# First experts and head projection as one program, and an unrolled start of the batch attention

## The chip, the cores and the metric

The kernel runs on one core of a Trainium2 chip. Its engines each run a queue of their own: TensorE (PE in the profile; PEld is its weight load), VectorE (DVE), ScalarE (ACT), GpSimd (POOL) and SyncE (SP, which issues DMAs here). They meet by semaphores. The metric is the device time of one execution in microseconds (us), the median of the runs; lower is better.

## The reference, cut to what matters

`x` is 16 sequences of 512 tokens with 128 features, that is 8192 tokens.

```python
x = L0_attn_x                                    # (16, 512, 128)
x = x + 0.5 * ffn0(layernorm(x))                 # routed experts: 40, top 6
x = x + attn0(layernorm(x))                      # 16 heads of 8
x = x + 0.5 * ffn0(layernorm(x))                 # the same experts again
x = x + 0.5 * ffn1(layernorm(x))                 # dense, hidden 384
x = x + attn1(layernorm(x))                      # one head of 128
x = x + 0.5 * ffn1(layernorm(x))

def attn0(x):
    Q = (x @ Wq.T + bq).reshape(B, S, H, dk)     # K and V likewise
    scores = einsum('bqhd,bkhd->hbqk', Q, K)
    attn = softmax(scores, axis=1)               # over the batch
    heads = einsum('hbqk,bkhd->bqhd', attn, V).reshape(B, S, dm)
    return heads @ Wo.T + bo
```

## The kernel before

x lies in SBUF as `xT`, 128 features by 8192 tokens, and is worked on in 16 tiles of 512 tokens. The kernel is a row of programs, each of them a block with one function per engine; between two programs all engines meet, and GpSimd clears the semaphores. The programs are: load, `first_experts` (names `moea_`), `head_projection` (`heads_in_`), `batch_attention` (`heads_`), `head_output` (`heads_out_`) and `late_stages` (`late_`, everything behind the first attention). Nothing is scheduled by a planner: each engine's order is the order in which the code is written, and tables of numbers such as `FAR`, `NEAR` and `ROUTE` say at which of a tile's 16 units a small step stands.

`Norm` does the layer norm of a tile: copy in (ScalarE, L296), four transposes (TensorE, L306), statistics and aggregate (VectorE, L319, L326), deviation (GpSimd, L331 and L334), rows (subtract the mean, multiply; L351 on ScalarE or L360 on VectorE), transposes back (L372), the cut in full and high (ScalarE, L381, L383) and the low part (L389 on VectorE, L397 on GpSimd). A product of float32 values is three products of such parts (`three_passes`, L262 to L264).

`Experts` runs 16 units a tile: gate and up product of unit u, the down product of unit u - 4 (`LAG`), on ScalarE silu and the cut of h (L634), on VectorE the multiplications (L766, L771), on GpSimd the low part of h (L709). `h_high` and `h_low` have `HOLD` = 8 buffers. While it runs a tile it prepares the norm of the next two (`prepare_next`); the first experts stop that at the last tile, the late ones (`followed`) go on for the dense stage behind them.

`head_projection` has a tile loop of its own. For q and k it makes the product, then splits product plus bias into three bfloat16 parts: ScalarE writes product plus bias (L1136) and its first part (L1142), VectorE the rest (L1179) and second part (L1183), GpSimd the third (L1161), SyncE stores them (L1120). v is added with its bias into `xT` (L1192), for which the whole x is first saved to DRAM in one transfer (L1112). The norm runs two tiles ahead, with its rows on VectorE.

`batch_attention` runs 64 steps, four for each of 16 heads. TensorE makes 8 units of scores a step (L1359), VectorE takes their largest over the batch (L1423), TensorE subtracts it (L1369), ScalarE takes exponentials (L1472), VectorE adds up (L1430), GpSimd multiplies (L1499) and TensorE makes the heads (L1382). The buffers turn by threes, so the loop (L1340) has three steps in its body.

## Time and profile before

| | us |
|---|---|
| median of 3 runs | 3072.08 |
| lowest, highest | 3069.92, 3072.99 |
| the profiled execution | 3072.81 |
| its span in the trace | 3071.0 |
| granted TensorE clock, mean | 0.972 |

The rows further down are from the one profiled execution. A row of the timeline has the start in us, the duration in us, the engine, the line of the code, the operation with its output and inputs, how many were merged (xN), and in brackets how long the engine was idle before it and what released it. Starts count from the beginning of the span. The granted clock is a share of TensorE's full 2.4 GHz.

### The profile page before, as it was taken

What the parts mean: (1) busy time and instruction counts of PE and PEld (TensorE: products, weight loads), DVE (VectorE), ACT (ScalarE), POOL (GpSimd) and SP (SyncE); (2) the same over time, 40 slices, a digit from 0 to 9 for tenths busy, and PEclk for the clock granted to TensorE, in tenths of its full rate; (3) what the DMA queues carried; (4) which work ended last, traced back from release to release, by engine and by line L of the source; (5) the groups of instructions that cost most, each with busy time, mean ns of one, the idle gap of its engine ahead of it and who ended that gap; (6) DMA issues with size and microseconds to landing.
All of it is one profiled execution on the core that took longest, in us unless ns stands there. A gap on an engine that the chain in (4) does not pass through costs nothing. (4 is left out here: it accounts for less than half of the span.)

```text
span 3071.0 us, 77897 instructions
## 1 busy us (share of the span) xinstructions
PE 2635.5 (86%) x25776; PEld 2026.8 (66%) x25776; DVE 2524.7 (82%) x4228; ACT 1876.2 (61%) x3247; POOL 2164.3 (70%) x1419
## 2 busy tenths in 40 slices
PE   5999999976677777777777777499999999999998
PEld 3777777754455555555555555277777777777776
DVE  5777777768899999999999999377777776777776
ACT  4666666645456666565666656266666666666665
POOL 3666666646799999999999999556666666751256
PEclk9999999988899999999999999789999999999999
DMA  3000000025111111111111111200000000000001
GB/s 115 1 1 0 0 0 0 1 86 133 41 36 36 33 33 32 31 35 31 31 32 33 31 31 28 112 1 1 0 0 0 0 0 1 0 1 1 0 18 38
DMA packets 85574, 77.02 MB, mean 25 GB/s; under 512 B 62832, under 2 KB 71408, under 8 KB 83952
## 3 DMA queue, kind: packets, MB, share of 16 engines
q1 hardware_dynamic: 83360, 71.35, 8.3%
q10 hardware_dynamic: 2128, 4.62, 0.4%
q8 instruction: 42, 0.69, 0.1%
q14 instruction: 44, 0.36, 0.0%
HBM read 50.76 MB, written 25.17 MB: 25 GB/s over the span
## 5 line engine op out<-in xcount | busy, mean ns | idle before, releaser
L1499 POOL TENSOR_TENSOR heads_e<-heads_e,heads_inverse 128x2048 f32<-128x2048 f32 x256 | 1049.1, 4104 | 96.0 <-ACT heads_inverse L1464 92.3
L1472 ACT ACTIVATE heads_e<-heads_score 128x1024 f32<-128x1024 f32 x512 | 511.2, 1024 | 385.2 <-PE heads_score L1369 371.4
L1423 DVE TENSOR_REDUCE heads_top<-heads_score 128x64 fp32r<-128x1024 f32 x512 | 601.9, 1220 | 11.4 <-PE heads_score L1359 11.4
L1430 DVE TENSOR_REDUCE heads_total<-heads_e 128x128 f32<-128x2048 f32 x256 | 583.9, 2281 | 0.0
L709 POOL TENSOR_TENSOR late_h_low<-late_h,late_h_high 128x512 fp32r<-128x512 f32 x256 | 330.2, 1290 | 210.9 <-ACT late_h_high L634 210.4
L1369 PE MATMUL heads_score<-heads_top,heads_minus 128*128 128x512 f32 x1024 | 365.4, 450 | 132.0 <-DVE heads_top L1423 126.1
L709 POOL TENSOR_TENSOR moea_h_low<-moea_h,moea_h_high 128x512 fp32r<-128x512 f32 x256 | 330.3, 1290 | 208.7 <-ACT moea_h_high L634 208.0
L1382 PE MATMUL heads_heads<-heads_e,heads_values 128*32 128x128 f32 x8192 | 290.9, 281 | 114.5 <-ACT heads_heads_out L1454 112.4
L1369 PEld LDWEIGHTS heads_score<-heads_top,heads_minus 128*128 128x128 f32 x1024 | 160.9, 191 | 284.2 <-DVE heads_top L1423 265.1
L1359 PEld LDWEIGHTS heads_score<-heads_queries,heads_keys 128*128 128x128 bf16 x8192 | 266.8, 100 | 112.7 <-issue 75.3
L1359 PE MATMUL heads_score<-heads_queries,heads_keys 128*128 128x64 bf16 x8192 | 304.9, 196 | 32.3 <-DMA heads_queries<-thirds_q 18.4
L1382 PEld LDWEIGHTS heads_heads<-heads_e,heads_values 128*32 128x32 f32 x8192 | 220.7, 109 | 131.8 <-issue 83.8
L766 DVE TENSOR_TENSOR late_up<-late_up,late_share 128x512 f32<-128x512 f32 x256 | 178.9, 699 | 105.7 <-PE late_up L264 92.6
L766 DVE TENSOR_TENSOR moea_up<-moea_up,moea_share 128x512 f32<-128x512 f32 x256 | 178.9, 699 | 103.6 <-PE moea_up L264 92.2
L673 ACT ACTIVATE moea_gated<-moea_gate 128x512 f32<-128x512 f32 x256 | 153.3, 599 | 176.5 <-PE moea_gate L264 176.1
L673 ACT ACTIVATE late_gated<-late_gate 128x512 f32<-128x512 f32 x256 | 153.5, 600 | 176.0 <-PE late_gate L264 175.7
L771 DVE TENSOR_TENSOR moea_h<-moea_up,moea_gated 128x512 f32<-128x512 f32 x256 | 177.1, 692 | 39.7 <-ACT moea_gated L673 29.8
L771 DVE TENSOR_TENSOR late_h<-late_up,late_gated 128x512 f32<-128x512 f32 x256 | 177.1, 692 | 39.0 <-ACT late_gated L673 29.2
L634 ACT ACTIVATE moea_h_high<-moea_h 128x512 fp32r<-128x512 f32 x256 | 159.9, 625 | 2.5 <-DVE moea_h L771 2.5
L634 ACT ACTIVATE late_h_high<-late_h 128x512 fp32r<-128x512 f32 x256 | 160.0, 625 | 1.5 <-DVE late_h L771 1.5
L957 POOL TENSOR_TENSOR late_h_low<-late_h,late_h_high 128x512 fp32r<-128x512 f32 x96 | 123.5, 1288 | 41.7 <-ACT late_h_high L909 41.4
L1461 ACT ACTIVATE heads_log<-heads_total 128x128 f32<-128x128 f32 x256 | 79.6, 311 | 66.6 <-DVE heads_total L1430 66.3
(269 smaller groups left out, 6067.8 us busy)
## 6 DMA issues: line engine op xcount, KB each, us to landing
heads_keys<-thirds_k SPq DMA_DIRECT2D x512, 32.0 KB
heads_queries<-thirds_q SPq DMA_DIRECT2D x512, 32.0 KB
thirds_q<-heads_in_thirdsq SPq DMA_DIRECT2D x48, 128.0 KB, 2.3
thirds_k<-heads_in_thirdsk SPq DMA_DIRECT2D x48, 128.0 KB, 2.3
xT<-in_xT SPq DMA_DIRECT2D x16, 256.0 KB, 2.7
x_kept<-xT SPq DMA_DIRECT2D x1, 4096.0 KB, 13.3
heads_kept<-heads_heads_out SPq DMA_DIRECT2D x256, 16.0 KB
heads_out_heads<-heads_kept SPq DMA_DIRECT2D x4, 1024.0 KB, 14.1
```

The source lines that it names most:

```text
L634: self.nc.scalar.activation(sh.h_high[u % sh.HOLD][:, :], sh.h[u % sh.KEEP][:, :], ACT.Copy).then_inc(sh.high_done, 1)
L673: nc.scalar.activation(sh.gated[u % sh.KEEP][:, :], sh.gate[u % 2][:, :], ACT.Silu).then_inc(sh.silu_done, 1)
L709: nc.gpsimd.tensor_tensor(sh.h_low[u % sh.HOLD][:, :], sh.h[u % sh.KEEP][:, :], sh.h_high[u % sh.HOLD][:, :], ALU.subtract).then_inc(sh.lo ...
L766: nc.vector.tensor_tensor(bank_of[:, :], bank_of[:, :], sh.share[parity][:, :], ALU.mult).then_inc(self.shared_done, 1)
L771: nc.vector.tensor_tensor(sh.h[u % sh.KEEP][:, :], bank_of[:, :], sh.gated[u % sh.KEEP][:, :], ALU.mult).then_inc(sh.h_done, 1)
L1359: part = nc.tensor.matmul(score[slot][:, b * HALF:(b + 1) * HALF], keys[:, c, b * P:(b + 1) * P], queries[:, r, b * P + half * HALF:b * P ...
L1369: part = nc.tensor.matmul(score[slot][:, bank * 512:(bank + 1) * 512], minus[:, :], top[half][:, :].unsqueeze(1).broadcast_to([P, 8, HALF] ...
L1382: part = nc.tensor.matmul(heads_bank[32 * g:32 * g + 32, j * P:(j + 1) * P], values[:, c, b, :], e[c][:, b // 2, :, b % 2], start=(c == 0 ...
L1423: nc.vector.tensor_reduce(top[half][:, :], score[slot][:, :].rearrange("p (b q) -> p q b", b=BATCH), AX.X, ALU.max).then_inc(top_done, 1)
L1430: nc.vector.tensor_reduce(total[slot % 2][:, :], e[slot][:, :, :, :].rearrange("p a q t -> p q a t"), AX.XY, ALU.add).then_inc(summed, 1)
L1472: nc.scalar.activation(e[c][:, :, half * HALF:(half + 1) * HALF, :], score[slot][:, :].rearrange("p (a t q) -> p a q t", a=BATCH // 2, t=2 ...
L1499: nc.gpsimd.tensor_tensor(e[piece][:, :, :, :], e[piece][:, :, :, :], inverse[piece % 2][:, :].unsqueeze(1).unsqueeze(3).broadcast_to([P, ...
```

## The change

There are four parts.

- `first_experts` and `head_projection` go, and `early_stages` comes: one program that runs `Experts` (now `followed`, so that it prepares the norm of the first two tiles of the heads) and then a new class `Heads` on the same banks and buffers. `Heads` has the norm three tiles ahead (copy, transposes, statistics and deviation) and its rows on ScalarE; the transposes use two banks in turn, `rstd` and `shift_by` have two buffers. The last down products of the experts stand between the heads' first products. ScalarE no longer writes product plus bias: VectorE forms the rest from the bank in one operation with the bias. x is saved tile by tile, behind each addition.
- `over_tiles_far` is the tile loop of `Heads`: 2 tiles, five passes of 2, then 4.
- `HOLD` is 6 instead of 8, with the table `H_SLOTS` for which buffer a unit uses; the waits of ScalarE's cut follow (also in `Dense`).
- `batch_attention` runs 7 steps ahead of its loop, 18 passes of three, and 3 steps behind, where it had 3, 20 passes, and 1.

```diff
+def over_tiles_far(eng, body):
+    body(0, 0)
+    body(1, 1)
+    with eng.Fori(1, TILES // 2 - 2) as i:
+        body(i * 2, 0)
+        body(i * 2 + 1, 1)
+    for t in range(TILES - 4, TILES):
+        body(t, t % 2)
...
+H_SLOTS = (0, 1, 2, 3, 4, 5) + (0, 1, 2, 3, 4) * 2
...
-    HOLD = 8
+    HOLD = 6
...
         act.wait_ge(sh.h_done, n + 1)
-        wait(act, sh.down_done, n - sh.HOLD + 1)
+        wait(act, sh.down_done, n - distance(H_SLOTS, u) + 1)
...
+class Heads:
+    def __init__(self, nc, k, m, sh, before):
+        self.product, self.v_bank = (sh.gate, sh.up[0:2]), sh.up[2]
+        self.turned, self.rest = (sh.bank, sh.y), sh.gated[2:4]
...
+    def scalar(self, act):
...
+        def tile(t, parity):
+            first(t, 0, parity)
+            if not beyond(t, 3):
+                copy_in(t + 3)
+            if not beyond(t, 1):
+                wait(act, self.v_done, t)
+                norm.cut_high(act, TILES + t + 1, 1 - parity, sh.route)
+            first(t, 1, parity)
+            if not beyond(t, 2):
+                norm.norm_rows_act(act, TILES + t + 2, parity, self.turned[parity])
+
+        self.before.last_high(act)
+        copy_in(2)
+        over_tiles_far(act, tile)
...
+    def gpsimd(self, pool):
...
+        def tile(t, parity):
+            third(t, 0, parity)
+            third(t, 1, parity)
+            if not beyond(t, 3):
+                deviation(t + 3, 1 - parity)
+
+        def deviation(t, parity):
+            pool.wait_ge(norm.normed, TILES + t - 1)
+            norm.deviation(pool, TILES + t, parity)
+            norm.offset(pool, TILES + t, parity)
...
+    def vector(self, dve):
...
+        def second(t, x, parity):
+            dve.wait_ge(self.first_done[x], t + 1)
+            wait(dve, self.third_done[x], t)
+            nc.vector.scalar_tensor_tensor(
+                self.rest[x][:, :], self.product[x][parity][:, :], k.biases[:, x:x + 1],
+                self.thirds[x][parity][:, 0, :], ALU.add,
+                ALU.subtract).then_inc(self.rest_done[x], 1)
+            dve.wait_ge(self.rest_done[x], t + 1)
+            nc.vector.tensor_copy(self.thirds[x][parity][:, 1, :],
+                                  self.rest[x][:, :]).then_inc(self.second_done[x], 1)
...
+        def moments(t, parity):
+            dve.wait_ge(norm.offset_done, TILES + t)
+            norm.moments(dve, TILES + t, self.turned[parity])
+            norm.aggregate(dve, TILES + t)
...
+    def tensor(self, pe):
...
+            project(t, 0, parity)
+            if is_first(t):
+                for i in range(1, before.LAG):
+                    before.last_down(pe, i)
+                pe.wait_ge(sh.h_done, TILES * SLICES)
+                pe.wait_ge(before.share_copied, TILES)
+            if not beyond(t, 1):
+                norm.turn_back(pe, TILES + t + 1, 1 - parity, sh.route)
+            project(t, 1, parity)
+            wait(pe, self.v_added, t)
...
+                norm.turn(pe, TILES + t + 3, True, self.turned[1 - parity])
+
+        before.last_down(pe, 0)
+        pe.wait_ge(norm.normed, TILES + 2)
+        norm.turn(pe, TILES + 2, True, self.turned[0])
+        over_tiles_far(pe, tile)
...
+            experts.tensor(pe)
+            heads.tensor(pe)
...
         def over_steps(eng, body):
 
-            for r in range(3):
-                body(r, r)
-            with eng.Fori(1, STEPS // 3) as i:
-                for r in range(3):
-                    body(i * 3 + r, r)
-            body(STEPS - 1, 0)
+            for s in range(7):
+                body(s, s % 3)
+            with eng.Fori(2, STEPS // 3 - 1) as i:
+                for r in range(1, 4):
+                    body(i * 3 + r, r % 3)
+            for s in range(STEPS - 3, STEPS):
+                body(s, s % 3)
```

The join on TensorE, before: the last down product of the experts, the two branches between the programs, and the first work of the heads.

```order
L262 MATMUL moea_y<-moea_h_high,wd_low 128x512
L263 MATMUL moea_y<-moea_h_low,wd_high 128x512
L264 MATMUL moea_y<-moea_h_high,wd_high 128x512
L850 UNCONDITIONAL_BRANCH
L1203 UNCONDITIONAL_BRANCH
L306 MATMUL heads_in_bank<-ident,heads_in_xs 128x128 x8
L372 MATMUL heads_in_back<-ident,heads_in_rows 128x128 x4
L262 MATMUL heads_in_q<-heads_in_high,proj_low 128x512
```

The same place now: the first of the four last down products, the turn of tile 2, the first product of the heads (into the bank that was the gate's), and then the other three, of which the first rows are shown.

```order
L275 MATMUL early_y<-early_h_high,wd_high 128x512
L320 MATMUL early_bank<-ident,early_xs 128x128 x4
L273 MATMUL early_gate<-early_high,proj_low 128x512
L274 MATMUL early_gate<-early_low,proj_high 128x512
L275 MATMUL early_gate<-early_high,proj_high 128x512
L273 MATMUL early_y<-early_h_high,wd_low 128x512
```

The branches are gone, and the forward and back turns of the first two tiles stand further up, in the experts' last tiles.

One tile of the heads on VectorE, before, in the loop:

```order
L319 BN_STATS heads_in_stats<-heads_in_bank 128x6 x4
L326 BN_AGGR heads_in_mv<-heads_in_stats 128x2 x4
L1176 REGISTER_ALU
L1179 TENSOR_TENSOR heads_in_restq<-heads_in_biasedq,heads_in_thirdsq 128x512
L1183 CAST heads_in_thirdsq<-heads_in_restq 128x512
L389 TENSOR_TENSOR heads_in_low<-heads_in_full,heads_in_high 128x512
L360 TENSOR_SCALAR heads_in_rows<-heads_in_bank,heads_in_mv,heads_in_rstd 128x128 x4
L1179 TENSOR_TENSOR heads_in_restk<-heads_in_biasedk,heads_in_thirdsk 128x512
L1183 CAST heads_in_thirdsk<-heads_in_restk 128x512
L1192 ISA
L1192 TENSOR_TENSOR xT<-heads_in_v,bv_row 128x512
```

And now (the rests lie in `early_gated`, the product of q in `early_gate`, that of k in `early_up`):

```order
L1174 SCALAR_TENSOR_TENSOR early_gated<-early_gate,biases,early_heads_thirdsq 128x512
L1179 CAST early_heads_thirdsq<-early_gated 128x512
L406 TENSOR_TENSOR early_low<-early_full,early_high 128x512
L1174 SCALAR_TENSOR_TENSOR early_gated<-early_up,biases,early_heads_thirdsk 128x512
L1179 CAST early_heads_thirdsk<-early_gated 128x512
L1190 REGISTER_ALU
L1192 ISA
L1192 TENSOR_TENSOR xT<-early_up,bv_row 128x512
L330 REGISTER_ALU
L334 BN_STATS early_stats<-early_bank 128x6 x4
L341 BN_AGGR early_mv<-early_stats 128x2 x4
```

The rows have left VectorE, and the statistics stand at the end of the tile, for the tile three ahead instead of two.

One tile of the heads on GpSimd, before and then now: the thirds come ahead of the deviation, and two operations for the offset follow it.

```order
L331 TENSOR_TENSOR heads_in_var<-heads_in_mv,eps 128x4
L334 TENSOR_TENSOR heads_in_rstd<-heads_in_var,minus_half 128x4
L1160 REGISTER_ALU
L1161 TENSOR_TENSOR heads_in_thirdsq<-heads_in_restq,heads_in_thirdsq 128x512
L1161 TENSOR_TENSOR heads_in_thirdsk<-heads_in_restk,heads_in_thirdsk 128x512
```

```order
L1150 TENSOR_TENSOR early_heads_thirdsq<-early_gated,early_heads_thirdsq 128x512
L1150 TENSOR_TENSOR early_heads_thirdsk<-early_gated,early_heads_thirdsk 128x512
L1161 REGISTER_ALU
L345 REGISTER_ALU
L346 TENSOR_TENSOR early_var<-early_mv,eps 128x4
L349 TENSOR_TENSOR early_rstd<-early_var,minus_half 128x4
L354 TENSOR_TENSOR early_minus_mean<-early_mv,minus_one 128x4
L358 TENSOR_TENSOR early_shift_by<-early_minus_mean,early_rstd 128x4
```

Behind the whole stage GpSimd now clears 54 semaphores; before it cleared 37 behind the experts and 32 behind the heads.

## Rows read from the trace of the kernel before

**Rows 1.** Busy time by stretch: window, its length, busy us (operations) by engine, clock, DMA, GB/s.

```profile
core 0: us, PE busy (x) PEld busy (x) DVE busy (x) ACT busy (x) POOL busy (x), PEclk, DMA share, GB/s
25.00:643.80 618.80, 602.45 (x2754) 476.47 (x2755) 459.61 (x1085) 395.29 (x702) 394.04 (x398) 1.00 0.02 7
...
664.40:764.60 100.20, 66.79 (x340) 51.55 (x340) 90.04 (x263) 62.19 (x107) 61.64 (x60) 0.89 0.49 120
...
780.00:1928.00 1148.00, 890.75 (x17266) 642.06 (x17263) 1139.63 (x768) 691.51 (x1083) 1053.21 (x317) 0.98 0.12 32
...
1984.00:3071.00 1087.00, 1042.61 (x5200) 835.66 (x5200) 799.15 (x2056) 700.89 (x1321) 614.47 (x613) 0.98 0.01 4
```

**Rows 2.** Timeline at the join of experts and heads, TensorE and ScalarE.

```profile
643.38 0.39 PE L264 MATMUL moea_up<-moea_high,wu_high 128*128 128x512 f32 x1
...
643.60 0.62 ACT L634 ACTIVATE moea_h_high<-moea_h 128x512 fp32r<-128x512 f32 x1
...
664.39 0.77 PE L262 MATMUL heads_in_q<-heads_in_high,proj_low 128*128 128x512 f32 x1 [4.07 <-DVE heads_in_low L389]
```

**Rows 3.** Timeline of VectorE in one tile of the head projection.

```profile
668.20 0.66 DVE L1179 TENSOR_TENSOR heads_in_restq<-heads_in_biasedq,heads_in_thirdsq 128x512 f32<-128x512 f32 x1
...
669.23 0.69 DVE L389 TENSOR_TENSOR heads_in_low<-heads_in_full,heads_in_high 128x512 fp32r<-128x512 f32 x1
670.22 1.37 DVE L360 TENSOR_SCALAR heads_in_rows<-heads_in_bank,heads_in_mv,heads_in_rstd 128x128 f32<-128x128 f32 x4 [0.30 <-POOL heads_in_rstd L334]
671.50 0.68 DVE L1179 TENSOR_TENSOR heads_in_restk<-heads_in_biasedk,heads_in_thirdsk 128x512 f32<-128x512 f32 x1
...
673.16 0.88 DVE L319 BATCH_NORM_STATS2 heads_in_stats<-heads_in_bank 128x6 f32<-128x128 f32 x4
...
674.44 0.66 DVE L1179 TENSOR_TENSOR heads_in_restq<-heads_in_biasedq,heads_in_thirdsq 128x512 f32<-128x512 f32 x1
```

**Rows 4.** GpSimd: timeline of the next tile; offset operation of the experts (min/median/max ns).

```profile
674.61 0.55 POOL L331 TENSOR_TENSOR heads_in_var<-heads_in_mv,eps 128x4 f32<-128x4 f32 x1 [0.72 <-DVE heads_in_mv L326]
675.24 1.19 POOL L334 TENSOR_TENSOR heads_in_rstd<-heads_in_var,minus_half 128x4 f32<-128x4 f32 x1
...
L339 POOL TENSOR_TENSOR moea_minus_mean<-moea_mv,minus_one x16: 198/202/203, 29.9 to 572.5; 128x4 f32<-128x4 f32 x16
```

**Rows 5.** Timeline of the last tiles of the heads and the next program's start.

```profile
756.73 1.65 DVE L1179 TENSOR_TENSOR heads_in_restk<-heads_in_biasedk,heads_in_thirdsk 128x512 f32<-128x512 f32 x1
...
763.23 0.68 DVE L1192 TENSOR_TENSOR xT<-heads_in_v,bv_row 128x512 f32<-128x512 f32 x1
...
763.39 1.15 POOL L1161 TENSOR_TENSOR heads_in_thirdsk<-heads_in_restk,heads_in_thirdsk 128x512 bf16<-128x512 f32 x1 [1.09 <-DVE heads_in_thirdsk L1183]
...
764.57 2.05 SPq L1120 DMA_DIRECT2D thirds_k<-heads_in_thirdsk  x3
771.67 2.73 SPq L1277 DMA_DIRECT2D heads_keys<-thirds_k  x8
```

**Rows 6.** Timeline of TensorE: a turn at its lower and at its full clock.

```profile
666.66 1.06 PE L372 MATMUL heads_in_back<-ident,heads_in_rows 128*128 128x128 f32 x4
...
671.73 0.63 PE L306 MATMUL heads_in_bank<-ident,heads_in_xs 128*128 128x128 f32 x4 [0.73 <-DVE heads_in_rows L360]
```

**Rows 7.** Timeline of ScalarE: four rows in the experts' first tile.

```profile
30.41 1.50 ACT L351 ACTIVATE moea_rows<-moea_bank,moea_shift_by,moea_rstd 128x128 f32<-128x128 f32 x4 [4.51 <-POOL moea_shift_by L343]
```

**Rows 8.** The line of the head output's addition, min/median/max ns.

```profile
L1574 DVE SCALAR_TENSOR_TENSOR xT<-heads_out_y,biases,xT x16: 750/751/753, 1956.2 to 1982.1; 128x512 f32 x12, 128x512 f32<-128x512 f32 x4
```

**Rows 9.** DMA issues: out, in, count, KB each, median us from issue to landing.

```profile
thirds_q<-heads_in_thirdsq SPq DMA_DIRECT2D x48, 128.0 KB, 2.3
```

**Rows 10.** Batch attention: VectorE's waits (us, times, longest), one of them, a stretch around it.

```profile
DVE heads_top L1423 <- PE heads_score L1359: 11.4, 11, 3.1
...
1251.11 2.36 DVE L1423 TENSOR_REDUCE heads_top<-heads_score 128x64 fp32r<-128x1024 f32 x2 [0.71 <-PE heads_score L1359]
...
1394.48 2.36 DVE L1423 TENSOR_REDUCE heads_top<-heads_score 128x64 fp32r<-128x1024 f32 x2 [0.73 <-PE heads_score L1359]
...
1248.00:1252.00 4.00, 4.00 (x55) 2.98 (x48) 3.29 (x3) 2.43 (x4) 2.82 (x1) 0.57 0.08 15
```

More of the change, by code:

```diff
@@ L297, in copy_in, with turn @@
                                   ACT.Copy).then_inc(self.x_copied, 1)
-    def turn(self, pe, t, apart=False):
+    def turn(self, pe, t, apart=False, bank=None):
         pe.wait_ge(self.x_copied, t + 1)
-        if self.own_back or apart:
+        if bank is not None:
+            wait(pe, self.normed, t - 1)
+        elif self.own_back or apart:
             wait(pe, self.normed, t)
@@ L641, in prepare @@
             if s == "copy":
-                if self.source is not None:
+                if self.source is not None and not beyond(t, 0):
                     act.wait_ge(self.x_loaded, (t + 1) * 16)
@@ L1091, in head_projection, with early_stages @@
+def early_stages(nc, k, prefix, source):
     with ExitStack() as ctx:
         m = Memory(nc, ctx, prefix)
-        norm = Norm(nc, k, m, m.ps("bank"), m.ps("back"), 2)
-        product = [[m.ps(f"{x}{i}") for i in range(2)] for x in "qk"]
-        v_bank = m.ps("v")
-        biased = [m.sb(f"biased{x}", [P, TILE], F32) for x in "qk"]
-        rest = [m.sb(f"rest{x}", [P, TILE], F32) for x in "qk"]
-        thirds = [[m.sb(f"thirds{x}{i}", [P, 3, TILE], BF16) for i in range(2)] for x in "qk"]
@@ L1128, in _ @@
+            heads.sync(sync)
         @block.scalar
         def _(act):
-            def tile(t, parity):
-                if in_tiles(t, 2):
-                    norm.copy_in(act, t + 2)
-                for x in range(2):
-                    act.wait_ge(qk_done[x], t + 1)
-                    wait(act, rest_done[x], t)
-                    nc.scalar.activation(biased[x][:, :], product[x][parity][:, :], ACT.Identity,
-                                         bias=k.biases[:, x:x + 1]).then_inc(full_done[x], 1)
-                    if isinstance(t, int):
-                        wait(act, stored[x][parity], 48 * (t // 2))
-                    else:
-                        act.wait_ge(stored[x][parity], (t - parity) * 24)
-                    nc.scalar.activation(thirds[x][parity][:, 0, :], product[x][parity][:, :],
-                                         ACT.Identity,
-                                         bias=k.biases[:, x:x + 1]).then_inc(first_done[x], 1)
-                    if x == 0 and not is_last(t):
-                        wait(act, v_done, t)
-                        norm.cut_high(act, t + 1, 1 - parity)
@@ L1149, in _ @@
-            norm.copy_in(act, 0)
-            norm.copy_in(act, 1)
-            norm.cut_high(act, 0, 0)
-            over_tiles(act, tile)
+            experts.scalar(act)
+            heads.scalar(act)
         @block.gpsimd
         def _(pool):
-            def tile(t, parity):
-                if in_tiles(t, 2):
-                    norm.deviation(pool, t + 2)
-                for x in range(2):
-                    pool.wait_ge(second_done[x], t + 1)
-                    nc.gpsimd.tensor_tensor(thirds[x][parity][:, 2, :], rest[x][:, :],
-                                            thirds[x][parity][:, 1, :],
-                                            ALU.subtract).then_inc(third_done[x], 1)
@@ L1196, in _ @@
-            for t in range(2):
-                norm.moments(dve, t)
-                norm.aggregate(dve, t)
-                norm.norm_rows(dve, t, t)
-            norm.cut_low(dve, 0, 0)
-            over_tiles(dve, tile)
+            experts.vector(dve)
+            heads.vector(dve)
         @block.tensor
         def _(pe):
-            def tile(t, parity):
-                pe.wait_ge(norm.n_copied, t + 1)
-                pe.wait_ge(norm.n_high, t + 1)
-                pe.wait_ge(norm.n_low, t + 1)
-                for x in range(2):
-                    wait(pe, first_done[x], t - 1)
-                    wait(pe, full_done[x], t - 1)
-                    three_passes(nc, product[x][parity][:, :], k.proj_part(x),
-                                 (norm.high[parity][:, :], norm.low[parity][:, :])
-                                 ).then_inc(qk_done[x], 1)
-                    if x == 0 and in_tiles(t, 2):
-                        norm.turn(pe, t + 2)
-                    if x == 0 and not is_last(t):
-                        norm.turn_back(pe, t + 1, 1 - parity)
-                wait(pe, v_added, t)
-                for c in range(CH):
-                    part = nc.tensor.matmul(v_bank[:, c * P:(c + 1) * P],
-                                            norm.full[parity][:, c * P:(c + 1) * P],
-                                            k.wv_full[:, 0:P], start=True, stop=True)
-                part.then_inc(v_done, 1)
```

238 lines of the change are left out of this document (129 added, 109 removed).

## The prediction

> **What bounds the kernel now.** I read the busy time by stretches first [rows 1], to see which engine sets each stage. The first experts (to 643.8 us) and all that follows 1984 us belong to TensorE: busy 602.45 of 618.80 us and 1042.61 of 1087.00 us. The batch attention (780 to 1928 us) belongs to VectorE, busy 1139.63 of 1148.00 us. Between experts and batch attention lie 136 us in which the work is small and the engines hand it to each other. The change works there, so I read the timeline of that part in order of time.
>
> At the join [rows 2] the experts' last up product ends at 643.38 + 0.39 = 643.77 us, and the first product of the heads starts at 664.39. The 20.6 us between hold the last down products, the last addition, the end of a program and the start of the next, and then a copy, transposes, statistics, rows, transposes, cuts, each waiting for the one before.
>
> Inside the head projection [rows 3] a tile repeats every 674.44 - 668.20 = 6.24 us. VectorE's operations stand end to start but for 0.30 us in which it waits for GpSimd: VectorE is the bound. The four row normalisations take from 670.22 to 671.50, 1.28 us. TensorE is busy 66.79 us of the 100.20 and ScalarE 62.19, 4.2 and 3.9 us a tile [rows 1].
>
> At the end [rows 5] VectorE's last addition into x ends at 763.91, GpSimd's last third at 764.54, SyncE's last issues at 766.62, and the next program's first instruction stands at 771.67: 7.8 us behind VectorE.
>
> **The change part by part**, against the profiled execution's 3072.81 us (span 3071.0). I count from the end of the last up product, 643.77, to the end of VectorE's last addition, 763.91: 120.1 us before.
>
> 1. *More in the experts.* They now prepare the first two tiles of the head projection within their own last two tiles. TensorE is the bound there and gets two groups of four transposes forward and one back, 0.63 us each at full clock [rows 6]: **+1.9**. The share of ScalarE, VectorE and GpSimd in it is covered, as each is busy 394 to 460 of 618.80 us [rows 1]; without that cover it would be some 3 us more.
>
> 2. *The first tile.* No program ends now, and products of the heads stand behind those of the experts. I follow the chain from the end of up. ScalarE's cut of the last h but one ends at 644.22, 0.45 us in [rows 2]; it then has four rows (1.50) [rows 7], the last cut (0.62) and a copy in (0.63 by the same kind): 3.2. TensorE turns that copy (0.63) and makes the first product, two starts of 0.22 (602.45 us over 2754 matrix operations) [rows 1] and 0.39: 4.7. It finishes three down products, nine operations, 2.1: 6.8; turns tile 1 back: 7.4; ScalarE cuts it in two passes: 8.6; VectorE does the low part 0.69, rest and cast 1.1, addition 0.68, statistics and aggregate 1.28 [rows 3, 5]: 12.3, and 0.3 for the semaphores: **12.6** from the end of up to the end of VectorE's first tile. All of it lies on the path; the down products hide only VectorE's own rest of q.
>
> 3. *Twelve full tiles.* VectorE loses the rows (1.28) and the wait for them (0.30). Its rest is now one operation from the bank with a bias where a subtraction in SBUF stood: nearest row 0.751 us [rows 8] against 0.66 to 0.68 [rows 3], 0.14 more for two. So 6.24 - 1.58 + 0.14 = **4.8 us** is the lower bound. ScalarE gives up two passes with bias and takes the rows: 3.9 - 1.2 + 1.5 = 4.2, covered. SyncE needs 2 x 2.05 us [rows 5], covered but near. GpSimd has two thirds of 1.15 [rows 5], the deviation's 0.55 + 1.19 and now two offset operations, 0.20 each where they were alone and 0.55 if they wait as the deviation does [rows 4]: 4.4 to 5.2 us with handovers. It takes the deviation of tile t + 3 when VectorE's tile t has ended, ahead of the next thirds. From there runs a second chain: deviation and offset 2.0 to 2.8, rows 1.5, then first cut of q and a copy 1.2, cut in two 1.1, and the low part of that tile is due one tile and 1.1 us after the start of the chain, so a tile must have 4.8 to 5.6 us. Besides, GpSimd's thirds now begin in the middle of VectorE's tile and meet a cast; such a meeting made a subtraction 1.65 us instead of 0.68 [rows 5]. I take **5.4 us**, near the long end of the chain, since the 0.55 row is from this very stage; 6.24 is the upper bound if nothing comes of it. 12 x 5.4 = **64.8**.
>
> The Trainium skill (SBUF — State Buffer, Who interferes with whom) calls the port pair of VectorE and GpSimd the only contention among engines, and an exclusive lock. The trace agrees with 1.65 against 0.68 us. By that rule a rest that reads the bank would take no part in it, and the tile would go to its floor of 4.8 us, 12 x 0.6 = 7 us below my sum; that case is within the last rival.
>
> 4. *The last three tiles* have no statistics: VectorE 3.5 us, SyncE 4.1 us, so SyncE sets them: **12.3**.
>
> 5. *The end* keeps its 7.8 us, and clears 54 semaphores where it cleared 32. Between SyncE's last issue and the next start stood 5.05 us, of which 2.3 for the landing [rows 9]; 2.75 us over 32 gives at most 0.09 each, 1.9 us for 22 more, and nothing at the least. I take the middle, **+1.0**.
>
> 6. *Saving x.* One transfer of 4 MB at the start of the heads becomes sixteen, each behind its addition in the experts, where the DMA share is 0.02 [rows 1]: hidden there. Uncovered only the last would cost its landing, about 2.3 us.
>
> 7. *Six buffers of h for eight.* A cut now waits for the down product five or six units back. TensorE does that of four units back within the unit itself, so the one five back is a whole unit old, nine operations, 2.0 us. **0**, here and in the late part; a wait there would cost 256 times.
>
> 8. *Batch attention.* The same 64 steps in the same order, seven ahead of the loop and three behind. VectorE's waits in the stage are 11.4 us in 11, 3.1 the longest [rows 10]; two belong to the start, the other nine are of 0.5 to 0.8 us, 6 us in all. One stands at 1251.11 in a stretch where the granted clock was 0.57, and the next like it 143 us later, while the loop turned every 53.5 us. They follow the clock, not the loop. So the unrolling has at most 6 us to win and, as far as this trace goes, nothing to lose: **0**, 3 us to either side.
>
> Sum: 1.9 + 12.6 + 64.8 + 12.3 = 91.6, 28.5 less than 120.1; less 1.0 makes 27.5. 3072.81 - 27.5 = 3045.3. The profiled execution is 0.73 above the median of the runs, so **3044.6 us**.
>
> **The rivals.** *A tile of the heads is no shorter* (15 in 100). For it: if a cast meets a third in every tile at 0.97 us each, or TensorE works at its lower level of 1.2 GHz, where a turn took 1.06 against 0.63 us [rows 6]; its 4.2 us a tile would then be about 6.7 and bind. Against: it mostly had its full clock with less work a tile (0.89 in the stage). With 6.25 to 7.3 us a tile: 3055 to 3067.
>
> *Slower* (8 in 100). TensorE's code for the batch attention now has a long straight stretch, and its loop stands elsewhere. If each of 18 turns made it wait for instructions, at a price like the 2.3 us of a small landing less the few tenths it can give, 2.0 us, that is 36 us: 3081. It decides from (27.5 + 6) / 18 = 1.9 us a turn. Against: before, the loop turned 20 times and VectorE never waited there.
>
> The Trainium skill (Runtime: NRT & Kernel Launch, Instruction fetch mechanics) says that a taken branch to code outside the fetched window stalls. The trace of before shows no such stall in this loop, and by the rule the answer could differ where the loop lies otherwise in the code.
>
> *More than forecast* (9 in 100). The tile at its floor (12 x 0.6 = 7 us) and the clock's falls gone from the batch attention (6 us): 3031 to 3037.
>
> **How the numbers follow.** The forecast, a tile of 4.8 to 6.0 us, has 68 in 100: 3037 to 3052. With parts of the first and last rival the range is 3035 to 3062. A measurement of this kernel can tell about 0.2%, 6 us, from no change. Faster by more 0.88; within 0.04, the upper end of the first rival; slower 0.08.
>
> **What would show it.** No program start between experts and heads; the first product of the heads within 5 us of the last up product; VectorE's tile near 5.4 us, with waits where the cut or the cast stands; the next program at about 744 us instead of 771.67; VectorE's waits in the batch attention near 11 us; the part behind it unchanged. A tile over 6.2 us, or waits every 53.5 us in the batch attention, would prove me wrong.

## The result, and the profile after

| | before | after |
|---|---|---|
| median, us | 3072.18 | 3046.48 |
| lowest, highest | 3069.92, 3072.99 | 3044.48, 3050.96 |
| profiled execution, us | 3072.81 | 3044.48 |
| its span | 3071.0 | 3042.7 |
| granted clock, mean | 0.972 | 0.975 |

The ratio is 0.9913, with a 95% interval of 0.9902 to 0.9925. Forecast were 3044.6 us, 3035 to 3062. The span is 28.3 us shorter. Busy time by stretch, after (columns as in [rows 1]):

```profile
core 0: us, PE busy (x) PEld busy (x) DVE busy (x) ACT busy (x) POOL busy (x), PEclk, DMA share, GB/s
25.00:643.80 618.80, 601.28 (x2764) 475.81 (x2765) 461.27 (x1101) 398.37 (x709) 397.02 (x403) 1.00 0.04 13
650.00:735.00 85.00, 60.88 (x341) 48.22 (x339) 80.20 (x204) 61.69 (x131) 61.84 (x88) 0.94 0.64 141
760.00:1900.00 1140.00, 884.60 (x17212) 638.31 (x17210) 1134.29 (x764) 688.67 (x1080) 1052.09 (x317) 0.98 0.13 32
```

The owners are those of before: TensorE in the experts, VectorE in the heads and the batch attention. Saving x raised the DMA share in the experts from 0.02 to 0.04.

The join after, in order of time, against [rows 2]:

```profile
643.84 0.40 PE L275 MATMUL early_up<-early_high,wu_high 128*128 128x512 f32 x1
...
648.37 0.63 PE L320 MATMUL early_bank<-ident,early_xs 128*128 128x128 f32 x4 [2.74 <-issue]
648.75 0.48 PE L273 MATMUL early_gate<-early_high,proj_low 128*128 128x512 f32 x1
...
657.06 0.72 DVE L1174 SCALAR_TENSOR_TENSOR early_gated<-early_gate,biases,early_heads_thirdsq 128x512 f32<-128x512 f32 x1
```

Up (the experts' last up product) ends at 644.24; the first product of the heads starts 4.5 us later, where it was 20.6. The last row is the start of VectorE's second tile: its first ended 12.8 us behind up.

One tile of VectorE in the loop, against [rows 3]:

```profile
684.47 0.75 DVE L1174 SCALAR_TENSOR_TENSOR early_gated<-early_gate,biases,early_heads_thirdsq 128x512 f32<-128x512 f32 x1 [0.17 <-issue]
685.25 0.43 DVE L1179 CAST early_heads_thirdsq<-early_gated 128x512 bf16<-128x512 f32 x1
685.60 0.68 DVE L406 TENSOR_TENSOR early_low<-early_full,early_high 128x512 fp32r<-128x512 f32 x1
686.20 0.74 DVE L1174 SCALAR_TENSOR_TENSOR early_gated<-early_up,biases,early_heads_thirdsk 128x512 f32<-128x512 f32 x1
686.98 1.20 DVE L1179 CAST early_heads_thirdsk<-early_gated 128x512 bf16<-128x512 f32 x1
688.10 0.68 DVE L1192 TENSOR_TENSOR xT<-early_up,bv_row 128x512 f32 x1
688.70 0.88 DVE L334 BATCH_NORM_STATS2 early_stats<-early_y 128x6 f32<-128x128 f32 x4
689.68 0.38 DVE L341 BATCH_NORM_AGGREGATE early_mv<-early_stats 128x2 f32<-128x6 f32 x4
689.98 0.72 DVE L1174 SCALAR_TENSOR_TENSOR early_gated<-early_gate,biases,early_heads_thirdsq 128x512 f32<-128x512 f32 x1
```

and GpSimd in it, against [rows 4]:

```profile
684.65 1.07 POOL L349 TENSOR_TENSOR early_rstd<-early_var,minus_half 128x4 f32<-128x4 f32 x1
685.63 0.71 POOL L354 TENSOR_TENSOR early_minus_mean<-early_mv,minus_one 128x4 f32<-128x4 f32 x1
...
686.74 1.16 POOL L1150 TENSOR_TENSOR early_heads_thirdsq<-early_gated,early_heads_thirdsq 128x512 bf16<-128x512 f32 x1
688.26 1.16 POOL L1150 TENSOR_TENSOR early_heads_thirdsk<-early_gated,early_heads_thirdsk 128x512 bf16<-128x512 f32 x1 [0.36 <-DVE early_heads_thirdsk L1179]
```

VectorE waits for nobody; the tile is 5.51 us. The cast of q takes 0.43 us, the same cast of k 1.20: it starts at 686.98, while GpSimd writes the third of q (686.74 to 687.90).

The end of the heads, against [rows 5]:

```profile
734.62 0.68 DVE L1192 TENSOR_TENSOR xT<-early_up,bv_row 128x512 f32<-128x512 f32 x1
...
736.49 2.04 SPq L1103 DMA_DIRECT2D thirds_k<-early_heads_thirdsk  x3
745.12 5.21 POOL L1557 MEMSET heads_queries<- 64x6144 bf16 x1 [9.20 <-POOLq L140]
```

The next program starts 9.8 us behind VectorE's last addition, where it was 7.8. VectorE's waits in the batch attention, against [rows 10]:

```profile
DVE heads_top L1475 <- PE heads_score L1411: 11.1, 11, 3.1
```

The same size as before. Read alone, this row says that the unrolling did nothing. That reading is wrong, as the first experiments show.

### The profile page after: what moved, and what is told of

It reads as the page before. It is cut to its first block and busy times, and to the rows that moved or that the text cites. A ratio compares the mean times of both kernels' runs of the same rounds, so it can differ in the third digit from the quotient of the medians.

```text
span 3042.7 us, 77696 instructions
## 1 busy us (share of the span) xinstructions
PE 2620.5 (86%) x25776; PEld 2019.7 (66%) x25776; DVE 2512.3 (83%) x4163; ACT 1878.5 (62%) x3279; POOL 2168.0 (71%) x1452
## 5 line engine op out<-in xcount | busy, mean ns | idle before, releaser
L1475 DVE TENSOR_REDUCE heads_top<-heads_score 128x64 fp32r<-128x1024 f32 x512 | 599.9, 1212 | 11.1 <-PE heads_score L1411 11.1
L727 POOL TENSOR_TENSOR early_h_low<-early_h,early_h_high 128x512 fp32r<-128x512 f32 x256 | 330.7, 1292 | 205.4 <-ACT early_h_high L652 205.2
L1411 PEld LDWEIGHTS heads_score<-heads_queries,heads_keys 128*128 128x128 bf16 x8192 | 266.7, 100 | 113.7 <-issue 75.1
L784 DVE TENSOR_TENSOR early_up<-early_up,early_share 128x512 f32<-128x512 f32 x256 | 178.8, 699 | 99.9 <-PE early_up L275 87.8
L691 ACT ACTIVATE early_gated<-early_gate 128x512 f32<-128x512 f32 x256 | 153.2, 599 | 170.0 <-PE early_gate L275 169.8
L789 DVE TENSOR_TENSOR early_h<-early_up,early_gated 128x512 f32<-128x512 f32 x256 | 177.0, 692 | 42.0 <-ACT early_gated L691 32.2
L652 ACT ACTIVATE early_h_high<-early_h 128x512 fp32r<-128x512 f32 x256 | 160.0, 625 | 1.9 <-DVE early_h L789 1.8
```

What stands on the lines that cost most here:

```text
L652: self.nc.scalar.activation(sh.h_high[H_SLOTS[u]][:, :], sh.h[u % sh.KEEP][:, :], ACT.Copy).then_inc(sh.high_done, 1)
L691: nc.scalar.activation(sh.gated[u % sh.KEEP][:, :], sh.gate[u % 2][:, :], ACT.Silu).then_inc(sh.silu_done, 1)
L727: nc.gpsimd.tensor_tensor(sh.h_low[H_SLOTS[u]][:, :], sh.h[u % sh.KEEP][:, :], sh.h_high[H_SLOTS[u]][:, :], ALU.subtract).then_inc(sh.low_ ...
L784: nc.vector.tensor_tensor(bank_of[:, :], bank_of[:, :], sh.share[parity][:, :], ALU.mult).then_inc(self.shared_done, 1)
L789: nc.vector.tensor_tensor(sh.h[u % sh.KEEP][:, :], bank_of[:, :], sh.gated[u % sh.KEEP][:, :], ALU.mult).then_inc(sh.h_done, 1)
L1411: part = nc.tensor.matmul(score[slot][:, b * HALF:(b + 1) * HALF], keys[:, c, b * P:(b + 1) * P], queries[:, r, b * P + half * HALF:b * P ...
```

## The experiments

Each run stands beside runs of the kernel before on the same chip, whose median there was 3073.6 to 3075.6 us. So variants are compared by their ratios to it. The changed kernel itself (e12) gave 0.9915. The 95% interval of such a ratio is some 0.17% to either side, 5 us (0.1% in e4 and e8, 0.24% in e6); what is smaller is read from the traces.

### Where the loop of the batch attention lies in TensorE's code

**e1**: the changed kernel with the old loop.

```diff
-            for s in range(7):
-                body(s, s % 3)
-            with eng.Fori(2, STEPS // 3 - 1) as i:
-                for r in range(1, 4):
-                    body(i * 3 + r, r % 3)
-            for s in range(STEPS - 3, STEPS):
-                body(s, s % 3)
+            for r in range(3):
+                body(r, r)
+            with eng.Fori(1, STEPS // 3) as i:
+                for r in range(3):
+                    body(i * 3 + r, r)
+            body(STEPS - 1, 0)
```

> The changed kernel, with the batch attention's loop as it was before: 3 steps ahead, 20 passes of three, 1 behind. My theory (the unrolling is worth nothing, its few waits follow the clock): the changed kernel's 3046.5 us within 3 us, VectorE's waits in the stage near 11 us as in both kernels. Rival (the unrolling costs or gains by the instructions that each turn must fetch): a difference of over 6 us, with waits that recur with the loop. A second thing to read: in the changed kernel the late experts gain 0.1 us a tile, some 1.3 us over 16 tiles. If that hangs on where the late loops lie in the code, it changes here.

Measured: 3101.7 us, ratio 1.0082 (1.0066 to 1.0099): slower than before, and by the ratios 51 us slower than the changed kernel. The wait row of VectorE, then TensorE and VectorE at a jump back of the loop, then a window behind it:

```profile
DVE heads_top L1474 <- PE heads_score L1410: 60.6, 18, 5.3
```

```profile
921.71 1.12 PE L1433 MATMUL heads_heads<-heads_e,heads_values 128*32 128x128 f32 x32 [1.77 <-ACT heads_heads_out L1505]
927.15 2.07 PE L1420 MATMUL heads_score<-heads_top,heads_minus 128*128 128x512 f32 x4 [4.33 <-issue]
...
930.14 2.35 DVE L1474 TENSOR_REDUCE heads_top<-heads_score 128x64 fp32r<-128x1024 f32 x2 [5.28 <-PE heads_score L1410]
```

```profile
927.00:931.00 4.00, 3.85 (x40) 3.05 (x44) 0.86 (x1) 2.40 (x4) 0.00 (x0) 0.50 0.26 70
```

TensorE stands still for 4.33 us and waits for nothing that the profile names (`issue`), where the order has the loop's jump back between these two groups. Behind it the granted clock is 0.50, its 1.2 GHz level, and VectorE loses 5.28 us. Ten such stalls lie in the stage, of 4.06 to 4.33 us. In this kernel the new form of the loop is worth 51 us against the old one. The reason that I gave for its 0 is gone.

**e5**: e1 with 32 idle transposes ahead of the first scores, on TensorE. **e6**: the kernel before with 37 of them.

```diff
+            for _ in range(32):
+                nc.tensor.transpose(score[2][:, 0:P], k.ident[:, :], k.ident[:, :])
             pe.wait_ge(minus_set, 1)
```

> The kernel of e1 (the changed one with the old loop of the batch attention, 3102 us), and 32 idle transposes of the identity on TensorE ahead of its first scores, 64 instructions with the weight loads, which no result uses. In e1 TensorE stands still for 4.3 us in about every second turn of that loop, ten times, and the profile names nothing that it waits for. My theory: the stall comes from where the loop's code lies. Its 1309 instructions (weight loads counted) begin 3543 behind the start of TensorE's code in e1, 3469 in the kernel before, 5207 in the changed one, and only the first stalls. 64 instructions further on it is gone: 3049 us, although TensorE has more to do. Rival: the stall belongs to the pair of merged program and a loop of 20 passes (what the waits count, or the state in which the stage before leaves the queues); then the 64 change nothing, 3100 us. The Trainium skill (Runtime: NRT & Kernel Launch, Instruction fetch mechanics) says that instructions come in blocks of 256; by that, the loop lies over one more block if it begins late in one, and 64 are a quarter of a block.

> The kernel before, and 37 idle transposes of the identity on TensorE ahead of the first scores of the batch attention, 74 instructions. The mirror of e5: they put its loop where it lies in e1, 3543 instructions behind the start of TensorE's code. My theory (the place of the loop alone makes the stall): ten stalls of 5.1 us, 3072 + 51 = some 3125 us, with TensorE standing still 4.3 us once in about two turns. Rival (the merged program is needed for it): 3073 to 3077 us, the price of the transposes at most, in a start that waits some 10 us for DMAs and memsets.

Measured: e5 3124.3 us, ratio 1.0160 (1.0143 to 1.0177), a miss: the stalls did not go but came at every one of the 19 jumps back, 2.7 to 3.2 us each. e6 3114.0, ratio 1.0112 (1.0088 to 1.0136), with nine stalls of 4.05 to 4.60. So the merged program isn't needed: 37 idle transposes cost the kernel before 34 us by the ratio, 39 by the medians, and e9 will show that it is not the transposes themselves that cost it. The four runs of e6 go from 3102.9 to 3120.7 us, so the number of stalls probably differs from one execution to the next; the profiled one was the slowest. A stall of e5 and one of e6:

```profile
1038.21 2.07 PE L1420 MATMUL heads_score<-heads_top,heads_minus 128*128 128x512 f32 x4 [2.99 <-issue]
```

```profile
949.84 2.07 PE L1369 MATMUL heads_score<-heads_top,heads_minus 128*128 128x512 f32 x4 [4.28 <-issue]
```

**e9**: e1 with 80 idle transposes, 48 of them at the end of the heads. **e10**: the kernel before with the new loop alone (the diff of e1 the other way round).

> The kernel of e1 again (the changed one with the old loop of the batch attention), now with 80 idle transposes ahead of the loop: 48 at the end of the heads' work on TensorE, 32 ahead of the first scores; 160 instructions. So far the loop ran without a stall where it began 3469 instructions behind the start of TensorE's code (before) and 5207 (changed), stalled in every second turn at 3543 (e1, e6) and in every turn at 3607 (e5). Here it begins at 3703. Theory A (what counts is the place within a block of 256: 141 and 87 are good, 215 and 23 are bad): 3703 is 119 into its block, so there is no stall, 3049 us and up to 5 more for the transposes. Theory B (what counts is how far the loop, or the jump back, lies behind something, and it gets worse with the distance until the whole is unrolled further): TensorE stalls in every turn again, 3110 to 3130 us. The unit of 256 instructions is from the Trainium skill (Runtime: NRT & Kernel Launch, Instruction fetch mechanics).

> The kernel before with the change's loop of the batch attention alone: 7 steps ahead, 18 passes, 3 behind. Its loop begins 5133 instructions behind the start of TensorE's code, 13 into a block of 256, beside 23 in e5, where every turn stalled by about 3 us. Theory A (place within a block): the change's own loop, which does no harm in the merged kernel, stalls here in nearly every turn, 17 times 3 to 4 us, 3125 to 3140 us. Theory B (an unrolled start protects the loop): no stall, 3072 to 3077 us.

Measured: e9 3048.0 us, ratio 0.9916 (0.9900 to 0.9933), no stall; e10 3147.0, ratio 1.0238 (1.0219 to 1.0256), a stall at each of its 17 jumps. VectorE's waits of e9, then of e10 and one of its stalls:

```profile
DVE heads_top L1478 <- PE heads_score L1412: 12.7, 12, 3.7
```

```profile
DVE heads_top L1424 <- PE heads_score L1360: 77.4, 25, 4.3
...
1082.50 2.07 PE L1370 MATMUL heads_score<-heads_top,heads_minus 128*128 128x512 f32 x4 [2.73 <-issue]
```

Theory A named the right outcome both times, though e10 came out 7 us above its 3125 to 3140; theory B was wrong both times. All in one table (the loop is 1309 instructions, each matrix operation with its weight load and without the waits that are instructions of their own; its start is counted in the same way from the order of the code; the stalls are those of the one profiled execution):

| kernel | start | mod 256 | stalls at jumps back | ratio |
|---|---|---|---|---|
| changed | 5207 | 87 | 0 of 17 | 0.9915 |
| e9 | 3703 | 119 | 0 of 19 | 0.9916 |
| before | 3469 | 141 | 0 of 19 | 1 |
| e1 | 3543 | 215 | 10 of 19 | 1.0082 |
| e6 | 3543 | 215 | 9 of 19 | 1.0112 |
| e10 | 5133 | 13 | 17 of 17 | 1.0238 |
| e5 | 3607 | 23 | 19 of 19 | 1.0160 |

The steps ahead of the loop and the distance from the start order nothing here; the place modulo 256 orders all seven kernels. Two things about it stay open. Modulo 512 orders them just as well (87, 119 and 397 without a stall, 471 in half, 13 and 23 in all), and no run tells the two units apart. And the places hang on the count: with the waits that are instructions of their own the loop has 1321, and it starts at 54 (changed and e9), 68 (before), 142 (e6), 150 (e1), 214 (e5) and 228 (e10) of 256. The three groups stay apart and in the same order, but in another part of the block. The Trainium skill (Runtime: NRT & Kernel Launch, Instruction fetch mechanics) says that TensorE holds 2048 instructions, refilled in blocks of 256, and that a taken branch to code outside a window of two blocks stalls. The unit fits the table. The window does not: the kernel before jumps back over 1309 instructions, five blocks, 19 times without a stall. The reading with which I began, that a late start makes the loop lie over one block more, is not borne out: by the count of the table all seven loops lie over six blocks (215 + 1309 = 1524, and six are 1536), and 13 and 23 start early. That the place of the loop decides is shown by the idle transposes, which made the stalls (e6) and took them away (e9); why it does is open, and so are the borders between 23 and 87 and between 141 and 215.

### What a tile of the heads costs

**e2**: VectorE's cast of k behind the addition.

```diff
                 ALU.subtract).then_inc(self.rest_done[x], 1)
+
+        def cast(t, x, parity):
             dve.wait_ge(self.rest_done[x], t + 1)
             nc.vector.tensor_copy(self.thirds[x][parity][:, 1, :],
...
             second(t, 0, parity)
+            cast(t, 0, parity)
...
                                     ALU.add).then_inc(self.v_added, 1)
+            cast(t, 1, parity)
```

> The changed kernel, with VectorE's cast of k put behind its addition into x, in every tile of the heads. In the changed kernel this cast takes 1.03 to 1.22 us where that of q takes 0.43, and it begins while GpSimd writes the third part of q. If the meeting stretches it, it falls to 0.43 here, the addition takes the meeting's place and reads a bank; if the addition is not stretched, a tile falls from 5.4 to 5.5 us to about 4.8, 13 x 0.65 = 8 us, to 3038. Rival 1: the addition (0.68) is stretched in its stead to 1.2 or more, and the time stays at 3046. Rival 2: the chain over GpSimd's deviation and ScalarE's rows sets the tile; then the cast is short, and VectorE waits 0.6 us a tile at the cut of the low part: 3046 as well.

Measured: 3042.9 us, ratio 0.9894 (0.9878 to 0.9911), by the ratios 6 us less than the changed kernel, where 8 were expected; the two intervals overlap, so the trace has to carry it. GpSimd's third of q in one tile, then VectorE there:

```profile
688.13 1.16 POOL L1150 TENSOR_TENSOR early_heads_thirdsq<-early_gated,early_heads_thirdsq 128x512 bf16<-128x512 f32 x1
```

```profile
688.25 0.68 DVE L1195 TENSOR_TENSOR xT<-early_up,bv_row 128x512 f32 x1
688.85 0.72 DVE L1181 CAST early_heads_thirdsk<-early_gated 128x512 bf16<-128x512 f32 x1
...
690.77 0.72 DVE L1174 SCALAR_TENSOR_TENSOR early_gated<-early_gate,biases,early_heads_thirdsq 128x512 f32<-128x512 f32 x1
```

The addition now runs beside the third and keeps its 0.68 us; the cast meets only its end. The twelve tiles take 720.05 - 661.41 = 58.6 us, 4.89 each, where they took 5.48, and VectorE still waits for nobody: the meeting set the tile, not the chain over deviation and rows. That is 7.1 us less; at the end 1.2 come back, as SyncE's last issue now ends 4.5 us behind VectorE's last addition and not 3.2. The Trainium skill (SBUF — State Buffer, Who interferes with whom) says that a VectorE operation with at most one input in SBUF, outside the modes that use two ports, stays out of GpSimd's way, while a cast may enter such a mode and then meet it. The two rows agree: 0.68 for the addition, with one operand in a bank, 1.20 for the cast.

**e3**: the rows back on VectorE (`norm_rows` ahead of the second of k, the four on ScalarE gone).

> The changed kernel, with the four rows of the norm back on VectorE (1.28 us before), between its low part and its rest of k; ScalarE loses them (1.50 us). It undoes the one part on which the term of the twelve tiles rests. My theory: VectorE is the bound, a tile goes from 5.4 to about 6.2 to 6.7 us, 11 to 17 us for 13 tiles: 3057 to 3063. Rival: the tile was short because the offset, the rests from the bank and the norm three tiles ahead took waits out, and VectorE has slack: under 5 us more, 3051 at most.

Measured: 3060.6 us, ratio 0.9954 (0.9936 to 0.9971), 12 us above the changed kernel. The rows take 1.36 us, and the cast of k is back at 0.43, since GpSimd's third now falls on the rows:

```profile
693.92 1.36 DVE L378 TENSOR_SCALAR early_rows<-early_bank,early_mv,early_rstd 128x128 f32<-128x128 f32 x4
...
695.98 0.43 DVE L1178 CAST early_heads_thirdsk<-early_gated 128x512 bf16<-128x512 f32 x1
```

So taking the rows away brought 1.36 us a tile and gave back 0.77 (1.20 - 0.43) at once, as the third slid under the cast. The rest is 0.6, and the tile of e3 is (734.70 - 661.65) / 12 = 6.09 against 5.48. From the experts' last addition to the heads' the traces have 92.2 us in e3 and 83.5 in the changed kernel, 8.8 of the 12; each of the two ratios behind the 12 has 5 us of uncertainty.

### The small terms

**e4**: the kernel before with six buffers of h and their waits. **e8**: the kernel before with two buffers for rstd and shift.

> The kernel before, with six buffers of h instead of eight, the same table of buffers and the waits that follow from it, and nothing else. My theory by the prediction: nothing, 3072.2 within 3 us. In the changed kernel the first experts turned 0.1 us a tile faster than before, 1.1 us by the fourteenth tile, and the late ones likewise. If the six buffers are the cause, both show here, at some 2.5 us in all; if not, the experts' tile is that of before (37.81 us) and the cause is among the two buffers of rstd and shift, or the place in the code.

> The kernel before with two buffers in turn for rstd and for the shift, and nothing else. The experts' tile is 37.81 us in the kernel before and with six buffers of h (e4), and 37.70 in the changed kernel and in e1 to e3. If the two buffers are the cause, it is 37.70 here, and the time falls by some 2.5 us in all (both expert stages and the dense ones); if not, it stays 37.81, 3072 to 3076 us.

Measured: e4 1.0002 (0.9992 to 1.0011), e8 0.9998 (0.9989 to 1.0008), both no change. But the experts' tile shows a difference. The same two additions, before and in e8:

```profile
469.77 0.68 DVE L719 TENSOR_TENSOR xT<-moea_y,xT 128x512 f32 x1
507.56 0.68 DVE L719 TENSOR_TENSOR xT<-moea_y,xT 128x512 f32 x1
```

```profile
468.83 0.68 DVE L719 TENSOR_TENSOR xT<-moea_y,xT 128x512 f32 x1
506.55 0.68 DVE L719 TENSOR_TENSOR xT<-moea_y,xT 128x512 f32 x1
```

37.79 us before and 37.72 in e8; the same tile takes 37.82 in e4 and 37.70 in the changed kernel. From the second tile to the fourteenth it is 37.77 to 37.82 in before and e4, and 37.69 to 37.75 in e8: the two buffers make it, the six do not. By the end of the first experts it is 1.3 us in e8. Its late experts gain as much, but the stages behind them give it back: the late part took as long as before (1086.8 against 1086.7 us), so less came of it than the 2.5 us I expected.

**e7**: the changed kernel with 44 more semaphores.

> The changed kernel with 44 more semaphores in the merged program, which nothing uses, so that GpSimd clears 98 behind it instead of 54. By my term (0.045 us each as the middle, 0.09 at most) the next program starts 2.0 us later behind SyncE's last issue (6.6 us now), 4.0 at most. The row of the changed kernel, where 22 more made 1.5 us, says 0.068 each: 3.0 us. Rival: the clearing is hidden behind the landing of the last DMA, and the 1.5 us come from elsewhere: then nothing.

Measured: ratio 0.9926 (0.9907 to 0.9946). From SyncE's last issue to the next start:

```profile
741.24 2.03 SPq L1103 DMA_DIRECT2D thirds_k<-early_heads_thirdsk  x3
752.99 2.73 SPq L1329 DMA_DIRECT2D heads_keys<-thirds_k  x8
```

9.72 us where it was 6.59: 3.13 for 44, 0.071 us each, all of it ahead of the next program.

**e11**: e2, and four engines clear a quarter of the semaphores each.

```diff
             @clearing.gpsimd
             def _(pool):
-                for semaphore in self.semaphores:
+                for semaphore in self.semaphores[0::4]:
                     pool.sem_clear(semaphore)
...
+            @clearing.vector
+            def _(dve):
+                for semaphore in self.semaphores[1::4]:
+                    dve.sem_clear(semaphore)
...
```

> The changed kernel with the cast of k behind the addition, as in e2 (3043, 5.8 us less than the changed kernel by the ratios), and the semaphores cleared by four engines, a quarter each, where GpSimd cleared all. The clearing costs 0.07 us a semaphore (e7: 3.1 us for 44), so 54 behind the heads cost 3.8, and those behind load, batch attention, head output and the end (10, 21, 12, 56) another 6.9. If the four engines clear beside one another: 2.9 us less behind the heads, 5 us less behind the others, 3035 us in all. Rival (the clears of four engines go through one place, or what is left is the landing of the last DMA): 3041 to 3043, as e2.

```profile
729.32 2.04 SPq L1118 DMA_DIRECT2D thirds_k<-early_heads_thirdsk  x3
735.03 2.99 SPq L1347 DMA_DIRECT2D heads_keys<-thirds_k  x8
```

ScalarE and SyncE have the other two quarters. 3.67 us, 2.9 less, to the tenth what was expected. Measured: 3033.5 us, ratio 0.9866 (0.9849 to 0.9882). It beats both kernels: 13.6 us below the changed one on the same chip. Of them some 6 are the cast (e2), the rest the clearing behind all programs, for which 7.9 were expected.

**e12**: the changed kernel beside e9 to e11.

> The changed kernel itself, beside e9 to e11 on one chip, as the common measure of all variants: 0.991 to 0.992 of the kernel before.

Measured: 3047.2 us, ratio 0.9915 (0.9898 to 0.9931).

## Why the prediction was right, and where it was not

The time came out 1.9 us above the forecast, but by a sum in which one step was wrong and its error did not show.

1. *More in the experts, +1.9.* Up ended 0.47 us later. The two buffers, which I had left out of the sum, gave 1.34 back by then (642.43 in e8 against 643.77), so the added work was 1.8. Counted from the experts' first addition, whose own place differs by up to 4 us between the traces, it is 1.8 as well, and 2.2 in e12. Right.
2. *First tile, 12.6.* 657.06 - 644.24 = 12.8. Right in size, and the chain is the one written down, but for 1.05 us in which ScalarE waits for GpSimd's shift ahead of its four rows, made up for by steps that were shorter. Some of the agreement is luck: in e1, e7 and e9, whose code is the same up to here, the tile took 14.1 to 14.3 us, with TensorE at its lower level (the turn of tile 2 took 1.08 us and not 0.63).
3. *Twelve tiles at 5.4, 64.8.* 722.81 - 657.06 = 65.75, 5.48 each. Right in size, half wrong in cause: I took 5.4 mainly from GpSimd's chain (4.8 to 5.6). e2 ran at 4.89 with the chain as it was. The meeting, which I named second, makes the tile; it falls on the cast, while the rests from the bank kept their 0.72 to 0.75 us. The waits that I expected at the cut or the cast are not there: the cast itself is longer.
4. *Last three, 12.3.* 735.30 - 722.81 = 12.5. Right.
5. *The end, 7.8 and +1.0.* 9.83. The semaphores' share is 22 x 0.071 = 1.6 (e7), in my bounds but above the middle; another 0.5 is that SyncE's issues ended 3.2 us behind VectorE and not 2.7. Mis-sized.
6. *Saving x: hidden.* The rows agree (DMA share 0.04 in the experts); no run took it apart.
7. *Six buffers, 0.* Right (e4).
8. *Batch attention, 0, "as far as this trace goes, nothing to lose".* Here the step failed. The waits of the stage did stay (11.1 against 11.4 us), so the difference of the two kernels was near 0. But not because the unrolling is free: the merged program moves the loop by 74 instructions, which alone costs the kernel before 34 to 39 us (e6) and makes the changed one 51 us slower with the old loop (e1), and the unrolling moves it on to a place that is good again. Alone it costs 73 us (e10). That the two moves cancel was luck, and without it the time would have been outside the range. My slower rival had this mechanism, a loop that "waits for instructions", at 2.0 us a turn and 8 in 100. Measured: some 4 us where every jump stalls ((3124.3 - 3048.0) / 19 = 4.0 in e5 against e9; 73.4 / 17 = 4.3 in e10), and 5.1 a stall in e1 (51 us over 10). The argument against it, that the loop of before never waited, held for its old place only. Of the six places tried three stall; they were not drawn at random, but 8 in 100 looks too small, and nothing in my working told that the new place is a good one. The rule of the Trainium skill (Runtime: NRT & Kernel Launch, Instruction fetch mechanics) that the prediction put beside this rival could not tell one place from another either, as this loop is over five blocks long wherever it starts.

The sum in the traces: 120.14 - 91.06 = 29.1 won between up and VectorE's last addition; 2.1 given back at the end, 0.5 at up; VectorE's first maximum of the scores 26.55 us earlier (753.57 against 780.12). Of the 29.1 the join and the first tile give 17.9 (30.7 before, from 643.77 to 674.44 [rows 2, 3], and 12.8 now), the twelve tiles 9.3 (75.1 before, from 674.44 to 749.52, and 65.75 now), the last three 1.9. The tiles have experiments behind them (e2, e3); no run takes the merging of the programs apart, and its 17.9, the largest share, is read from the two traces.

Batch attention and head output took 1.6 longer, the late part 3.4 less: 28.3. That late part was forecast unchanged. Its experts give 1.3 of the 3.4, as the two buffers did in e8 (1.1). Another 2.4 lie ahead of the late experts' first addition, where TensorE reached its full clock earlier. The first 70 us of the stage, before and after (columns as in [rows 1], the clock is the 0.78 and the 0.85):

```profile
1985.00:2055.00 70.00, 59.23 (x245) 46.46 (x246) 43.40 (x122) 39.32 (x71) 35.70 (x42) 0.78 0.00 1
```

```profile
1960.00:2030.00 70.00, 58.00 (x257) 45.90 (x258) 44.33 (x124) 41.45 (x74) 36.20 (x43) 0.85 0.00 1
```

The granted clock is 0.85 there in e12 as well, and 0.78 in e2 and e8. Why it differs is open, as are the 1.6, which in e12 were 1.5 and in e9, at another place in the code, -0.3.

## What to carry to other kernels

A hardware loop has a place in the code, and in this kernel its jump back was free or cost 4 to 5 us by that place alone; whoever adds or takes instructions ahead of a long loop on TensorE should look there for `issue` waits that recur with the turn, and try a few idle instructions as the cheapest remedy. Moving work off the engine that binds also moves what runs beside it: here an addition that reads a bank was a better neighbour of a GpSimd operation than a cast. The semaphores that one engine cleared between programs were on the path, and four engines cleared them beside one another.

## What was not expected of the hardware

- TensorE's stalls at a loop's jump: 2.7 to 4.6 us each, in none, about half or all of the jumps, ordered by the loop's start modulo 256 (or 512) instructions; behind one the granted clock was 0.50. The cause is open.
- Clearing a semaphore takes 0.071 us on GpSimd (3.13 us for 44), and clearing on four engines took 2.9 us off 54.
- Two buffers for two small tiles of 128x4 made a tile of the experts nearly 0.1 us shorter (37.79 to 37.72 in e8), though TensorE, the bound, neither reads nor writes them. Why is open.
